# Gated attention with 464-column chunks, unrolled, the first pass issued one chunk ahead

## The diff under test

The chunks are 464 columns wide (four of 464 and one of 448, 5 a tile). All loops over heads and tiles are unrolled. The PSUM banks alternate through the running number of the chunk, since 5 is odd. `w`, `vs` and the sums have three tiles instead of two, `e` five chunks instead of four. TensorE issues the first-pass product of the next chunk ahead of the keys product of this one; the two halves of a tile's value product are issued apart, the second a tile later. The waits of `score`, `keys` and `weights`, and the orders of ScalarE and of VectorE within a chunk, are as before.

```diff
-    SW = 384
-    NC = L // SW
+    SW = 464
+    chunks = spans(L, SW)
+    NC = len(chunks)
...
-    NA = len(SCORE_A)
-    EB = 4
+    NA, NB, WB = len(SCORE_A), len(SCORE_B), 3
+    EB = NC
...
-        w = ph.sb("w", [128, 2, L])
-        vs = ph.sb("vs", [128, 2, dh])
+        w = ph.sb("w", [128, WB, L])
+        vs = ph.sb("vs", [128, WB, dh])
...
-        def bank(first, c):
-            return ps[:, first[c % len(first)], 0:SW]
+        def bank(first, t, c):
+
+            return ps[:, first[(NC * t + c) % len(first)], 0:chunks[c][1]]
...
-                    pair(h, AHEAD, one, 0, True)
-                    with eng.Fori(1, (QT - AHEAD) // 2) as i:
-                        pair(h, AHEAD + 2 * i, one, 2 * i, False)
+                    run(h, AHEAD, one, 0, QT - AHEAD, True)
...
-            rounds, left = (nhb - 2) // 3, (nhb - 2) % 3
-            with eng.Fori(0, rounds) as i:
-                for u in range(2, 5):
-                    step(head(u, i), head(u - 1, i), head(u - 2, i))
-            for u in range(nhb - left, nhb):
-                step(head(u), head(u - 1), head(u - 2))
+            for n in range(2, nhb):
+                step(head(n), head(n - 1), head(n - 2))
...
-                def pair(a, ta, b, tb, opening):
-                    for k in range(2):
-                        first = opening and k == 0
-                        for c in range(NC):
-                            if b:
-                                keys(b, tb + k, c)
-                            if a:
-                                score(a, ta + k, c)
-
-                            if b and c:
-                                weights(b, tb + k, c - 1)
-                            elif b and not first:
-                                weights(b, tb + (k - 1), NC - 1)
-                            if not b:
-                                continue
-                            if c >= NC - NO and not first:
-                                if opening and c == NC - NO:
-
-                                    pe.wait_ge(s_output_taken, b.n + 1)
-                                values(b, tb + (k - 1), 1 - k, c - (NC - NO), start=opening)
+                def run(a, ta, b, tb, tiles, opening):
+
+                    if a:
+                        score(a, ta, 0)
+                    for n in range(NC * tiles):
+                        k, c = n // NC, n % NC
+                        if a and n + 1 < NC * tiles:
+                            score(a, ta + (n + 1) // NC, (n + 1) % NC)
+                        if not b:
+                            continue
+                        t = tb + k
+                        keys(b, t, c)
+                        if c:
+                            weights(b, t, c - 1)
+                        elif t:
+                            weights(b, t - 1, NC - 1)
+                        if c == NC - 1 and t >= 1:
+                            values(b, t - 1, 0)
+                        if c == 1 and t >= 2:
+                            values(b, t - 2, 1)
```

More of the change, by code:

```diff
@@ L2043, in gated_attention @@
         bturned = ph.sb("bturned", [128, 128], BF16)
-        dpart = ph.sb("dpart", [128, 2, NC])
-        djunk = ph.sb("djunk", [128, 2, NC])
+        dpart = ph.sb("dpart", [128, WB, NC])
+        djunk = ph.sb("djunk", [128, WB, NC])
         zero = ph.sb("zero", [128, 2])
-        dsum = ph.sb("dsum", [128, 2])
-        drec = ph.sb("drec", [128, 2])
+        dsum = ph.sb("dsum", [128, WB])
+        drec = ph.sb("drec", [128, WB])
         osb = ph.sb("osb", [128, NO, OS])
@@ L2059, in gated_attention, with part, steps @@
         tps = ps[:, :, :].bitcast(BF16)[:, SCORE_A[0], 0:128]
-        def bank(first, c):
-            return ps[:, first[c % len(first)], 0:SW]
+        def bank(first, t, c):
+            return ps[:, first[(NC * t + c) % len(first)], 0:chunks[c][1]]
+        def part(c):
+            return slice(chunks[c][0], chunks[c][0] + chunks[c][1])
         def nothing(*_):
             pass
-        def steps(eng, pair, sums=nothing, logs=nothing, turn=nothing, flush=nothing, begin=nothing,
+        def steps(eng, run, sums=nothing, logs=nothing, turn=nothing, flush=nothing, begin=nothing,
                   attend=nothing, end=nothing):
@@ L2077, in step @@
                 if h or two:
-                    pair(h, 0, two, QT - AHEAD, False)
+                    run(h, 0, two, QT - AHEAD, 2, False)
                 if one:
@@ L2081, in step @@
                 if h or two:
-                    pair(h, 2, two, QT - AHEAD + 2, False)
+                    run(h, 2, two, QT - AHEAD + 2, 2, False)
                 if one:
@@ L2085, in step @@
                 if h or two:
-                    pair(h, 4, two, QT - AHEAD + 4, False)
+                    run(h, 4, two, QT - AHEAD + 4, 2, False)
                 if two:
@@ L2091, in step, with head @@
                         attend(one)
-                    pair(h, AHEAD, one, 0, True)
-                    with eng.Fori(1, (QT - AHEAD) // 2) as i:
-                        pair(h, AHEAD + 2 * i, one, 2 * i, False)
+                    run(h, AHEAD, one, 0, QT - AHEAD, True)
                 end(h, one, two)
-            def head(n, i=0):
-                return Head(n + 3 * i, n % 3, i + n // 3)
+            def head(n):
+                return Head(n, n % 3, n // 3)
             step(head(0), None, None)
             step(head(1), head(0), None)
-            rounds, left = (nhb - 2) // 3, (nhb - 2) % 3
-            with eng.Fori(0, rounds) as i:
-                for u in range(2, 5):
-                    step(head(u, i), head(u - 1, i), head(u - 2, i))
-            for u in range(nhb - left, nhb):
-                step(head(u), head(u - 1), head(u - 2))
+            for n in range(2, nhb):
+                step(head(n), head(n - 1), head(n - 2))
             step(None, head(nhb - 1), head(nhb - 2))
@@ L2157, in step @@
                         load(two.n + 3, two.buf)
[L2159 to L2163, removed]
+                for n in range(nhb - 1):
                     step(Head(n + 1, (n + 1) % 3, None), Head(n, n % 3, None), n + 3 < nhb)
@@ L2173, in _ @@
             def _(pe):
-                pe.sem_inc(s_output, 2)
+                pe.sem_inc(s_output, WB)
                 pe.wait_ge(s_id, 16)
@@ L2180, in product @@
                     return pe.matmul(out, cols(ops[lhs][0:rows, buf, :], 128)[:, tile, :],
-                                     ops[rhs][0:rows, buf, c * SW:(c + 1) * SW], start=start, stop=stop)
+                                     ops[rhs][0:rows, buf, part(c)], start=start, stop=stop)
                 def begin(h):
@@ L2194, in score @@
                     for n, (q, k, rows) in enumerate(score_sets):
-                        last = product(bank(SCORE_A, c), q, k, rows, h.buf, t, c, n == 0, n == len(score_sets) - 1)
+                        last = product(bank(SCORE_A, t, c), q, k, rows, h.buf, t, c, n == 0, n == len(score_sets) - 1)
                     last.then_inc(s_scored, 1)
@@ L2202, in keys @@
                     for n, (q, k, rows) in enumerate(score_sets):
-                        last = product(bank(SCORE_B, c), k, q, rows + (3 if n == 0 else 0), h.buf, t, c, n == 0,
+                        last = product(bank(SCORE_B, t, c), k, q, rows + (3 if n == 0 else 0), h.buf, t, c, n == 0,
                                        n == len(score_sets) - 1)
@@ L2209, in weights, with values @@
                     pe.wait_ge(s_weighted, CHUNKS * h.n + NC * t + (c + 5 - len(GATE)))
-                    product(bank(GATE, c), gate[1], gate[0], gate[2], h.buf, t, c, True, True).then_inc(s_gate, 1)
-                def values(h, t, k, o, start=False, stop=False):
+                    product(bank(GATE, t, c), gate[1], gate[0], gate[2], h.buf, t, c, True, True).then_inc(s_gate, 1)
+                def values(h, t, o):
                     if o == 0:
                         pe.wait_ge(s_values, QT * h.n + t + 1)
+                        if t == 0:
+                            pe.wait_ge(s_output_taken, h.n + 1)
@@ L2216, in values @@
                     for g in range(G):
-                        last = pe.matmul(ps[g * dh:(g + 1) * dh, O_BANK + o, 0:OS], vs[:, k, :],
-                                         w[:, k, g * OW + o * OS:g * OW + (o + 1) * OS],
-                                         start=start, stop=stop, skip_group_check=True)
+                        last = pe.matmul(ps[g * dh:(g + 1) * dh, O_BANK + o, 0:OS], vs[:, t % WB, :],
+                                         w[:, t % WB, g * OW + o * OS:g * OW + (o + 1) * OS],
+                                         start=t == 0, stop=t == QT - 1, skip_group_check=True)
@@ L2253, in flush @@
                     weights(two, QT - 1, NC - 1)
+                    values(two, QT - 2, 1)
                     for o in range(NO):
-                        values(two, QT - 1, 1, o, stop=True)
+                        values(two, QT - 1, o)
                 def attend(one):
```

(48 more changed lines are left out.)

## What the kernel has to compute

```python
attn = softmax(einsum('bhnd,bhmd->bhnm', q, k) * scale, axis=-1)
gw = softmax(einsum('bhnd,hmd->bhnm', q, gp) / t, axis=-1)
group_weight = einsum('bhnm,bhkm->bhnk', gw, gw)
attn = attn * group_weight
attn = attn / (attn.sum(axis=2, keepdims=True) + 1e-08)   # a sum over the queries
out = einsum('bhnm,bhmd->bhnd', attn, v)
```

## Baseline

| what | value |
|---|---|
| time, median of 3 | 9940.93 us (9935.53 to 9943.99) |
| the profiled execution's own time; its span | 9942.48 us; 9940.6 us |
| gated attention in the span | about 3260 to 6440 us |
| first-pass maximum, VectorE, x2592 | 1438.1 us busy, 555 ns each; idle before 495.0 us, 479.9 of it for the score product |
| first-pass exponential, ScalarE, x2592 | 1508.1 us busy, 582 ns each; idle before 499.4 us, 467.2 of it for the maximum |
| second-pass exponential, ScalarE, x2592 | 1252.7 us busy, 483 ns each; idle before 130.8 us |
| weighing, VectorE, x2592 | 1418.1 us busy, 548 ns each; idle before 35.6 us |
| value products, TensorE, x6912 | 600.3 us busy, 422 ns each |

### One profiled run, no edit

How to read it: one execution, slowest core, us unless ns; L and a number is a source line. 1 busy time by engine, 2 the same in 40 slices (tenths; PEclk the granted TensorE clock), 3 DMA queues, 4 the chain that set the end, 5 groups by cost and what they waited for, 6 DMA issues and landing times. The chain is left out here.

```text
span 9940.6 us, 159486 instructions
## 1 busy us (share of the span) xinstructions
PE 7787.8 (78%) x42468; PEld 3591.0 (36%) x42468; DVE 6985.3 (70%) x15202; ACT 4769.7 (48%) x10416; POOL 1693.3 (17%) x1484
## 2 busy tenths in 40 slices
PE   4956777776674899999999999944565599999994
PEld 2422333333341333333333333322344344444442
DVE  4869999994344788888888888749632366666662
ACT  0273333332223788888888888710137322222230
POOL 0006777772220000000000000012134100000000
PEclk9969999998875899999999999977775699999996
DMA  4147666663352010011110111041442434434425
GB/s 160 46 173 204 195 193 195 193 182 113 159 166 79 15 29 24 21 29 29 29 29 16 28 29 29 3 185 39 177 150 56 91 74 83 83 76 87 87 47 175
DMA packets 427120, 939.21 MB, mean 94 GB/s; under 512 B 140029, under 2 KB 263861, under 8 KB 397688
## 3 DMA queue, kind: packets, MB, share of 16 engines
q1 hardware_dynamic: 421400, 925.71, 32.7%
q10 hardware_dynamic: 5184, 7.08, 0.2%
HBM read 679.86 MB, written 252.72 MB: 94 GB/s over the span
## 5 line engine op out<-in xcount | busy, mean ns | idle before, releaser
L2350 DVE TENSOR_REDUCE at_nmax<-at_ps 128x384 f32 (+1 forms) x2592 | 1438.1, 555 | 495.0 <-PE at_ps L2180 479.9
L2281 ACT ACTIVATE at_junk<-at_ps,at_nmax 128x384 bf16<-128x384 f32 x2592 | 1508.1, 582 | 499.4 <-DVE at_nmax L2350 467.2
L2326 DVE SCALAR_TENSOR_TENSOR at_w<-at_ps,at_e 128x384 f32<-128x384 f32 x2592 | 1418.1, 548 | 35.6 <-PE at_ps L2180 29.7
L2278 ACT ACTIVATE at_e<-at_ps 128x384 f32<-128x384 f32 x2592 | 1252.7, 483 | 130.8 <-PE at_ps L2180 127.9
L2708 ACT ACTIVATE at_w<-at_ps 128x768 f32<-128x768 f32 x648 | 524.9, 810 | 1344.3 <-PE at_ps L2637 1344.2
L2180 PE MATMUL at_ps<-at_ka,at_qa 96*128 96x384 bf16 x2592 | 889.3, 343 | 231.6 <-ACT at_junk L2281 146.1
L799 POOL TENSOR_TENSOR ss_read<-ss_state,ss_cb 128x768 f32<-128x768 f32 x576 | 1042.2, 1809 | 147.3 <-DVE ss_state L926 110.0
L2745 DVE TENSOR_REDUCE at_nmax<-at_ps 128x1 f32<-128x384 f32 x1296 | 681.3, 553 | 401.0 <-PE at_ps L2611 341.6
L871 ACT ACTIVATE ss_ps<-ss_dt,ss_a_rate 128x768 f32<-128x768 f32 x576 | 521.3, 905 | 916.7 <-DVE ss_state L926 912.0
L2180 PE MATMUL at_ps<-at_qa,at_ka 99*128 99x384 bf16 x2592 | 863.9, 333 | 84.1 <-ACT at_e L2278 58.4
L2180 PE MATMUL at_ps<-at_kb,at_qb 96*128 96x384 bf16 x2592 | 881.1, 340 | 0.0
(11 more groups left out here) (214 smaller groups left out, 12023.6 us busy)
## 6 DMA issues: line engine op xcount, KB each, us to landing
ss_cb<-c_rows SPq DMA_DIRECT2D x1152, 192.0 KB, 3.5
split<-ps_p SPq DMA_DIRECT2D x72, 576.0 KB, 6.1
gn_x<-x SPq DMA_DIRECT2D x12, 2304.0 KB, 19.0
plain<-ps_y SPq DMA_DIRECT2D x24, 1152.0 KB, 4.2
at_rel<-rel_h SPq DMA_DIRECT2D x108, 216.0 KB
xn<-gn_x SPq DMA_DIRECT2D x9, 2304.0 KB, 9.6
at_xs<-split SPq DMA_DIRECT2D x36, 576.0 KB
at_xs<-split SPq DMA_DIRECT2D x36, 432.0 KB
```

The source lines that it names most:

```text
L2278: act.activation(e[:, (NC * k + c) % EB, :], bank(SCORE_B, c), ACT.Exp).then_inc(s_keys_exped, 1)
L2281: act.activation(junk[:, c % NA, :], bank(SCORE_A, c), ACT.Exp, bias=nmax[:, ta + k, c:c + 1], accum_out=zsum[:, ta + k, c:c + 1]).then_in ...
L2326: dve.scalar_tensor_tensor(w[:, k, c * SW:(c + 1) * SW], bank(GATE, c), 1.0, e[:, (NC * k + c) % EB, :], ALU.mult, ALU.mult, accum_out=dpa ...
L2350: dve.tensor_reduce(nmax[:, ta + k, c:c + 1], bank(SCORE_A, c), AX.X, ALU.max, negate=True).then_inc(s_max_taken, 1)
```

## Forecast, written ahead of the run

ScalarE and TensorE taking turns were to bound the gated attention: 2040 steps x 2.4 us = 4,900 us, plus about 250, against 3,180 now, giving 11,900 us (13,500 at clock 0.50). Predicted 12,300 us, range 11,500 to 13,700.

## On the chip

Change in run time: +20.9%.

The changed kernel takes 12,020.15 us (median; 12,006.54 to 12,026.34), against 9,938.23 us for the kernel before beside it: 1.209 times as long, 95% interval 1.207 to 1.211. That is 2,082 us more, and all of it lies in the gated attention: its first-pass exponentials begin at 3,112 us before and 3,115 us after, and the last copy of its output starts at 6,492 us before and 8,559 us after.

The account below looks back on a forecast made before the run.

Parts of the forecast that it names:

- The direction and the mechanism: Gated attention: keys(n) stands behind waiting score(n+1), so ScalarE and TensorE take turns; slower by over 0.2%, chance 0.93.
- the clock would land between its levels, nearer the full one: TensorE's granted clock in gated attention: expected between full (11,900 us in all) and 0.50 (13,500 us), nearer full.
- TensorE would be busy only about half of the time: Gated attention: with ScalarE and TensorE taking turns, TensorE's busy share would be only about half.
- The price of the clock: Gated attention: at clock 0.50 four matmuls cost 0.8 us more a step; 12,300 us predicted against 11,900 at full clock.
- The step of a chunk: Gated attention, both passes together: 2.4 us a step instead of 1.26, nothing overlapping it; 3.2 us at clock 0.50.
- the hand-over from TensorE to its reader: Gated attention step: time from the last matmul's end until the reader starts, taken as 0.15 us.
- The saving of fixed costs by fewer, wider chunks: Gated attention: cutting the chunks from 2592 to 2160 saves fixed costs; no size given.
- The strongest way to the other side: Gated attention: if the wait did not bite, stage about 2,700 us, kernel 9,450 us; chance of faster 0.05.

## Looking back

### Why the prediction was right, and where its sizes were off

The main cause is the place of one product in TensorE's order. With the first-pass product of chunk n+1 issued ahead of the keys product of chunk n, on two PSUM banks, it must wait until ScalarE has taken the first-pass exponential of chunk n-1; ScalarE's next instruction needs the keys product that stands behind it. TensorE and ScalarE take turns. Undoing this order alone, with the wider chunks, the unrolled loops and the ring of three kept, took the kernel from 12,020 to 9,632 us; putting it alone into the kernel before took that from 9,937 to 12,701 us.

- The direction and the mechanism held as forecast from the waits in the code: the keys product behind a product that waits, and nothing overlapping the chain. Both conditions, the two banks and the keys product behind the one that waits, were shown apart. With a third bank for the first pass (and one instead of two for the gate product) the kernel took 9,850 us in spite of the lead; with two banks, but the keys product issued first, 10,187 us.
- The forecast that the clock would land between its levels, nearer the full one, held: 0.79 in the stage. Where between the two levels it would land was a judgement, worked out from no row. The forecast that TensorE would be busy only about half of the time missed: it was busy 71% (1,065.7 of the 1,500 us from 4000 to 5500 us). The price of the clock was forecast as 400 us of the 12,300 (from 11,900); computing the gate product three times, which brought the clock to 0.99, gave back 483 us. The Trainium skill, page TensorE: Matmul & The Clock Gate, section A second HAM failure mode: psum-queue depth-cycling, tells of a kernel whose short idle times between groups of matmuls let the clock go back and forth. The trace agrees: 0.94 in one 10 us stretch and 0.57 in the next.
- The step of a chunk was mis-sized, 2.4 us at the full clock and 3.2 at half, where the trace has 2.24 and 2.97. That over-estimate is 0.16 us x 2040 = 330 us at the full clock; the clock's price was, by the run just named, some 80 us too low. Together these estimates make up about 250 of the 280 us by which the median is below the point forecast (12,020 against 12,300), so the number came as close as it did partly because two sizes were off in opposite directions. The term that failed is the hand-over from TensorE to its reader, taken as 0.15 us: it is 0.03 us here (a matmul shown as ending at 5201.03, the exponential starting at 5201.06). The rest of the 0.16 us is the last matmul, 0.40 us against 0.36. The 0.15 us came from a row of VectorE, and the reader in this chain is ScalarE. In the kernel before, an idle VectorE also started its maximum 0.14 us after the product (ending at 4300.92), and an idle ScalarE its second-pass exponential 0.03 us after it (ending at 5054.64); what makes VectorE's longer was not tried:

```profile
4300.60 0.32 PE L2180 MATMUL at_ps<-at_kb,at_qb 96*128 96x384 bf16 x1
...
4301.06 0.56 DVE L2350 TENSOR_REDUCE at_nmax<-at_ps 128x384 f32 x1 [0.51 <-PE at_ps L2180]
...
5054.31 0.33 PE L2180 MATMUL at_ps<-at_qb,at_kb 96*128 96x384 bf16 x1
...
5054.67 0.49 ACT L2278 ACTIVATE at_e<-at_ps 128x384 f32<-128x384 f32 x1 [2.81 <-PE at_ps L2180]
```
- The saving of fixed costs by fewer, wider chunks was named but given no size. It is there: the maximum and the weighing together kept VectorE busy for 2,740.5 us instead of 2,856.2, the two exponentials ScalarE for 2,579.5 us instead of 2,760.8. In the changed kernel it bought nothing, as both engines stood waiting. The order of before, with the rest of the change, is 306 us faster than the kernel before; which of its parts gives that was not tried apart.
- The strongest way to the other side put the kernel at 9,450 us if the wait did not bite. With the wait taken away by a third bank and the lead kept it took 9,850 us, and without the lead 9,632 us: the gain of the rest of the change was put at some 490 us and is 306.

### What to carry to other kernels

Before an instruction is moved ahead in an engine's queue, write down what it waits for and what now stands behind it: if the engine that must release it next needs something from behind it, the two engines take turns, however idle both are. Here a lead of one chunk wanted one PSUM bank more: with three banks for the product issued ahead, TensorE's waits for its reader fell from 427.7 to 3.5 us in 1,500 us. Even so the lead gained nothing, as the order without it was the fastest of those tried (9,632 us against 9,850). With two banks, the keys product put back in front gave back 1,833 of the 2,389 us that the lead cost. A hand-over time is read from a row with the same reading engine, and one that had been idle.

### What the runs showed of the hardware

Adding work to an engine that mostly waits can shorten a kernel: 4,320 more matmuls, from computing the gate product three times, took the changed kernel from 12,020 to 11,538 us, with the granted clock of TensorE up from 0.79 to 0.99 in the gated attention. Nearly the same busy time came with two different clocks: from 4000 to 5500 us TensorE was busy 1,065.7 us at 0.79 in the changed kernel, and 1,073.4 us at 0.70 with the lead alone in the kernel before. What makes this difference was not tried.
